# Attention's second quarter moved ahead of sgT's transposes in the TensorE loop of a fused attention and gated-FFN kernel

## The diff under test

In the loop's TensorE list `attend(b, p, 1)` moves from behind `gate_up(b + 1, 1 - p, 1)` to directly behind `attend(b, p, 0)`. No instruction is added or taken away, the lists of the other engines stay, and so do the steps before and behind the loop.

```diff
@@ -589,12 +589,12 @@
                     scores(b + 1, 1 - p, 0)
                 if live(b):
                     attend(b, p, 0)
+                    attend(b, p, 1)
                 if live(b - 1):
                     turn_back(b - 1)
                 if live(b + 1):
                     gate_up(b + 1, 1 - p, 1)
                 if live(b):
-                    attend(b, p, 1)
                     attend(b, p, 2)
```

## The computation

```python
xn = _layernorm(x)                                   # x: (16, 512, 128)
xQK = einsum('btd,de->bte', xn, QK)
scores = einsum('bte,bue->btu', xQK, xn) / sqrt(128)
attn = softmax(scores, axis=2)
av = einsum('btu,bud->btd', attn, xn)
s = einsum('btd,de->bte', av, VO)
gate = einsum('bsd,hd->bsh', xn, wg)                 # wg, wu, wd: int weights / 127
up = einsum('bsd,hd->bsh', xn, wu)
h = silu(gate) * up
g = silu(einsum('bsh,dh->bsd', h, wd))
out = x + s * g
```

## Where the time went without the edit

| what | value |
|---|---|
| time, median of 3 runs | 236.03 us (235.52 to 236.1) |
| the profiled execution, its own time | 235.74 us |
| its span in the profile | 233.7 us |
| TensorE busy (matmuls) | 227.4 us, 97% |
| VectorE busy | 211.2 us, 90% |
| ScalarE busy | 183.9 us, 79% |
| GpSimd busy | 166.2 us, 71% |
| chain that ended last | PE 92%, DVE 4%, DMA 1%, ACT 1% |
| ScalarE's scaling waits for TensorE's transposes | 21.1 us in 13 waits |

### Profiler output for the unedited kernel

How to read it: one execution, slowest core, us unless ns; L and a number is a source line. 1 busy time by engine, 2 the same in 40 slices (tenths; PEclk the granted TensorE clock), 3 DMA queues, 4 the chain that set the end, 5 groups by cost and what they waited for, 6 DMA issues and landing times.

```text
span 233.7 us, 4583 instructions
## 1 busy us (share of the span) xinstructions
PE 227.4 (97%) x1375; PEld 196.9 (84%) x1375; DVE 211.2 (90%) x467; ACT 183.9 (79%) x422; POOL 166.2 (71%) x166
## 2 busy tenths in 40 slices
PE   7989999999999999999999999999999999999994
PEld 5768889898898989889898988989888888988892
DVE  3899799998989899898989989898998989899875
ACT  3587887979698787969979696997969699787961
POOL 3777458869595886958688696858959588844751
PEclk9999999999999999999999999999999999999999
DMA  5600000101201030100301012010401001001002
GB/s 180 213 0 4 0 1 0 48 1 58 80 0 45 0 135 0 45 0 0 135 0 45 0 48 87 0 45 0 132 3 45 0 0 45 0 1 48 32 13 90
DMA packets 5880, 9.21 MB, mean 39 GB/s; under 512 B 624, under 2 KB 2032, under 8 KB 5872
## 3 DMA queue, kind: packets, MB, share of 16 engines
q1 hardware_dynamic: 5440, 8.59, 10.6%
q10 hardware_dynamic: 432, 0.52, 0.6%
HBM read 4.92 MB, written 4.19 MB: 39 GB/s over the span
## 4 chain that ended last, share of the span: by engine, by line
PE 92%; DVE 4%; DMA 1%; ACT 1%; issue 0%; POOL 0%; DVEq 0%
PE front_ps L347 23%; PE score_ps L347 18%; PE ffn_ps L347 14%; PE probsT_ps L426 12%; PE gate_ps L347 10%; PE up_ps L347 9%; PE ffn_ps L482 3%; PE front_ps L357 3%; DMA x_all<-in_x 1%; DVE neg_max L972 1%; DVE act_g L978 1%; PE probsT_ps L347 1%; DVE stats L1058 0%; POOL rstd L228 0%; DVE stats L934 0%
## 5 line engine op out<-in xcount | busy, mean ns | idle before, releaser
L273 POOL TENSOR_TENSOR h_lo<-h,h_hi 128x512 fp32r<-128x512 f32 x47 | 60.1, 1291 | 41.2 <-ACT h_hi L725 41.2
L740 ACT ACTIVATE probs<-score_ps,neg_max 128x512 f32<-128x512 f32 x64 | 44.3, 703 | 2.7 <-DVE neg_max L972 2.7
L972 DVE TENSOR_REDUCE neg_max<-score_ps 128x1 f32<-128x512 f32 x64 | 43.4, 680 | 3.2 <-PE score_ps L347 3.2
L967 DVE TENSOR_TENSOR probsT_lo<-probsT_ps,probsT_hi 128x512 fp32r<-128x512 f32 x64 | 43.3, 682 | 0.4 <-ACT probsT_hi L745 0.4
L745 ACT ACTIVATE probsT_hi<-probsT_ps 128x512 fp32r<-128x512 f32 x64 | 38.3, 603 | 1.3 <-PE probsT_ps L426 1.3
L426 PE MATMUL probsT_ps<-ident,probs 128*128 128x128 f32 x256 | 37.6, 273 | 0.4 <-ACT probs L740 0.4
L751 ACT ACTIVATE tanh_g<-gate_ps 128x512 f32<-128x512 f32 x48 | 29.0, 604 | 10.2 <-PE up_ps L347 10.0
L978 DVE SCALAR_TENSOR_TENSOR act_g<-tanh_g,gate_ps 128x512 f32<-128x512 f32 x48 | 32.8, 683 | 3.0 <-ACT tanh_g L751 2.4
L426 PEld LDWEIGHTS probsT_ps<-ident,probs 128*128 128x128 f32 x256 | 30.5, 140 | 5.3 <-ACT probs L740 0.9
L347 PE MATMUL front_ps<-probsT_hi,xv_hi 128*128 128x256 f32 x124 | 34.7, 280 | 0.0
L347 PE MATMUL front_ps<-probsT_hi,xv_lo 128*128 128x256 f32 x124 | 34.7, 280 | 0.0
(11 more groups left out here) (125 smaller groups left out, 547.5 us busy)
## 6 DMA issues: line engine op xcount, KB each, us to landing
x_all<-in_x SPq DMA_DIRECT2D x15, 256.0 KB, 2.7
out_dram<-x_all SPq DMA_DIRECT2D x15, 256.0 KB, 2.0
out_dram<-x_all SPq DMA_DIRECT2D x2, 128.0 KB, 1.7
wg_i<-in_w_gate_t ACTq DMA_DIRECT2D x1, 192.0 KB, 3.1
wu_i<-in_w_up_t ACTq DMA_DIRECT2D x1, 192.0 KB, 3.2
wd_i<-in_w_down_t SPq DMA_DIRECT2D x1, 192.0 KB, 2.5
x_all<-in_x ACTq DMA_DIRECT2D x1, 128.0 KB, 3.0
x_all<-in_x SPq DMA_DIRECT2D x1, 128.0 KB, 2.8
```

The source lines that it names most:

```text
L273: nc.gpsimd.tensor_tensor(h_lo[p][j][:, :], h[j][:, :], h_hi[p][j][:, :].bitcast(F32), ALU.subtract).then_inc(h_lo_ready[j], 1)
L740: nc.scalar.activation(probs[i][:, :], score_ps[i % 2][:, :], ACT.Exp, bias=neg_max[p][:, i:i + 1], accum_out=row_sum[p][:, i:i + 1]).then ...
L967: nc.vector.tensor_tensor(probsT_lo[p][:, :, s], probsT_ps[i % 2][:, :].rearrange("p (k t) -> p k t", k=TILES), probsT_hi[p][:, :, s].bitc ...
L972: nc.vector.tensor_reduce(neg_max[p][:, i:i + 1], score_ps[i % 2][:, :], AX.X, ALU.max, negate=True).then_inc(max_done[i], 1)
```

## On the chip

Run time went up by 1.7%.

| | before | after |
|---|---|---|
| time, median | 235.79 us (235.52 to 236.1, 4 runs) | 239.66 us (239.65 to 240.07, 4 runs) |
| profiled execution: its own time, span | 235.74 us, 233.7 us | 240.07 us, 238.0 us |
| granted TensorE clock, mean over the span | 0.998 | 1.0 |

The ratio of the runs is 1.017, with a 95% interval of 1.0158 to 1.0182; by the medians the change costs 3.9 us. That is far outside the scatter of the runs, though less than 2% of the time. The clock has no part in it.

What follows compares the result with a forecast made beforehand. TensorE, busy 97% of the span, was taken to bound the loop. A new wait of 0.41 us in each of 12 steps gave 4.9 us, so 236.0 + 4.9 = 240.9 us, range 238.8 to 242.3.

Steps and rivals of the forecast that it cites:

- TensorE bounds the loop: In the loop, TensorE was taken as the bound: busy 97% of the span, its matmuls without a gap in the stretch read.
- nothing in the change makes work: On every engine, the change was said to remove and add no work, only move six matmuls taking 0.70 us ahead.
- The path from sgT's transposes through ScalarE to probs' transposes: Through scalings, tanh and exp in each step: 0.72 + 2.30 us and about 0.13, together 3.15 us.
- The release: From the exp's end to probs' transposes, with the first weight load: about 0.13 us of the path.
- the 0.72 us from the transposes to the scaling: From the start of sgT's transposes on TensorE to ScalarE's four scalings at 104.70: 0.72 us of the path.
- a slack of 0.3 us: At probs' transposes, spare time before the change, said to become a wait of about 0.41 us in each step.
- 0.41 us a step: TensorE's new wait for the exp before probs' transposes, about 0.41 us in each of 12 steps.
- What hangs on ScalarE: ScalarE's queue of scalings, tanh and exp was said to hang on sgT's transposes, busy without a break until 107.00.
- the branch through h: h was to come 0.70 us later, at 108.47, still ahead of its product at about 108.97.
- The strongest way to an unchanged time: In most steps the exp ends over 0.4 us earlier against TensorE, so time stays 236.0 us; chance of same 0.07.
- The step read: The one loop step whose timeline gave the prediction its times, with sgT's scalings starting at 104.70.

## Afterwards

### Why the prediction was right: a fixed path through ScalarE outlasts what TensorE has left to do beside it

The main cause of the 3.9 us: in each of the 12 loop steps TensorE now stands idle for 0.26 to 0.33 us before it can transpose the first probabilities of a step, because the exp that makes them comes 0.70 us later than before. ScalarE works its list in order, the four scalings of sgT's transposes, the tanh of the gate product, then that exp, and both entries of that list were put 0.70 us back. With the exp cut from 512 to 128 columns, and all else as in the change, 2.9 of the 3.9 us went away (ratio to the kernel before 1.0048 instead of 1.017); the same cut in the kernel before moved nothing (0.9998).

Point by point:

- That TensorE bounds the loop, so that any wait of it is paid in full, was right. In the stretch of eleven steps before the change its matmuls cover 150.93 of 150.93 us. Each step grew from 13.72 to 14.07 us, and nothing gave that back. ScalarE's and VectorE's busy times didn't grow (182.5 and 211.0 us against 183.9 and 211.2 us).
- That nothing in the change makes work was right, but for one small item: a run of four transposes that is released late takes 0.66 us, and 0.42 us to the next product, where it took 0.60 and 0.36 us. The first weight load used to begin 0.10 us ahead of its transpose (107.32 and 107.42), under the matmuls of attention; now both begin together, at 109.27. That 0.06 us a step wasn't in the sum.
- The path from sgT's transposes through ScalarE to probs' transposes was the right one. Its length was put at 3.15 us, against 3.44 us of TensorE's own work beside it. Two kinds of step alternate: the path measures 3.06 us in one and 2.99 us in the other. Two terms of the sum were too long. The release was taken as 0.13 us and is 0.05 us. And the 0.72 us from the transposes to the scaling were read in one step, the slower kind; in every other step they are 0.63 us. So the true slack was 0.38 and 0.45 us, not 0.3 us. A kernel that moved only half of the quarter, 0.35 us, bears it out: it lost 0.25 us in all, where a slack of 0.3 us would have cost about 1.3 us.
- The two misses and the one omission cancel in part: 0.41 us a step was forecast as the wait, and the wait is 0.30 us on average; with the 0.06 us that the sum had left out, a step is 0.35 us longer. That cancelling is luck. Twelve steps give 4.2 us by the trace and 3.9 us by the medians, where 4.9 us was forecast from a start of 236.0 us that four runs put at 235.79 us. 239.66 us lies inside the range of 238.8 to 242.3 us.
- What hangs on ScalarE was put down to sgT's transposes alone. The order of the list makes the gate product a second entry, with little to spare behind the first. With only the product 0.70 us later and the transposes in place, the tanh waited 0.40 us for it, came 0.52 us later (so the product had 0.18 us to spare in that kind of step), and the kernel lost 2.3 us. With only the transposes later (1.03 us, the product even earlier) it lost 8.3 us. So putting only the transposes back in their place leaves 2.3 of the 3.9 us. The counterpart, the product in its place with the transposes 0.70 us late, wasn't run.
- That the branch through h (tanh, two VectorE operations, the third gate product) holds was right: h was ready 0.46 us before its product (110.00 against 110.46). A part of this room is TensorE's own lateness. With the exp cut to 128 columns the weight load of that product waited 0.15 to 0.18 us for h in seven of the twelve steps, but the product didn't start later for it. That kernel stayed 1.0 us behind the kernel before; a part of this is what the exp still cost in every second step, about 0.07 us each, and the rest isn't explained.
- The strongest way to an unchanged time was a step that isn't typical. The step read was indeed not typical of all, but the other kind differs by 0.08 us, where over 0.3 us was needed: the slack in it would have had to be 0.70 us and is 0.45 us.

The Trainium skill, page "Trainium Architecture — The Big Picture", section "Inside one NeuronCore", says that each engine has its own instruction stream and that they meet only at semaphores. The traces agree: moving matmuls on TensorE left the 2.30 us from the scaling's start to the end of the exp's sum as they were, and only moved their start.

### What to carry to other kernels

On a saturated engine the order of independent work is not free: what is put ahead of a producer must fit into the slack of the round trip that the producer starts. Read that slack as the engine's own work between the producer and the next instruction that depends on it, less the other engine's path, start to start (here 3.44 us less 3.06 us), and read it in steps of each kind, as it decides what a move costs: here 0.25 us in all for one of 0.35 us, and 3.9 us for one of 0.70 us. And look at each entry into the other engine's ordered list, not only at the first.

### What the runs showed of the hardware

- A busy share hides short waits of TensorE. After the change its matmuls cover 153.51 of 154.77 us in eleven steps, 1.26 us short, while those steps are 3.84 us longer than before; the starts of matmuls show the whole loss.
- Between two ScalarE instructions without a wait the step from start to start is shorter than the instruction (a 0.62 us tanh is followed after 0.48 us). For the exp with a sum, 384 columns less saved 0.32 us from its start to the reading of the sum; the 0.23 us expected had been taken from the starts of a tanh and of scalings, of which the latter have a column of scales as operand. The Trainium skill, page "ScalarE: Activation LUTs", section "What ACT_TABLE_LOAD costs", gives 0.833 ns for each column, by which 384 columns are an estimated 0.32 us; the traces of the kernel before with either exp agree (0.57 and 0.25 us).
- Steps of even and odd batches differ by 0.07 to 0.09 us between TensorE's transposes and ScalarE's scaling, in the kernel before and after alike (0.72 and 0.63 us; 0.71 and 0.64 us). Why wasn't tried.
